# Two more tiles of every sixteen supers fetched row by row, on ScalarE and SP, in a graph layer on one core

## The edit

ScalarE now fetches the eighth tile of one super in sixteen, SP that of another, and each half of that of a third: 192 rows each, twelve to every super, where ScalarE alone fetched 128 rows, ten to a super. ScalarE places one row ahead of the Exp, six behind it, two between the two copies of the carry and three behind them; before it was three, three and four. `x` is copied into one table with Q, so that SP loads a window of both with one DMA per half, four windows deep, and loads the window numbers into registers four supers at a time. VectorE makes the messages of a super ahead of the add of `x` and of the shifts, where they came behind.

```diff
-ROW_SLOT, ROW_TILE = 14, TILES - 1
-ROWS = 10
-ROW_TURNS = -(-P // ROWS)
+ACT_SLOT, SP_SLOT, SHARED_SLOT, ROW_TILE = 14, 12, 1, TILES - 1
+SHARED = P // 2
+ROWS = 12
+ROW_TURNS, SHARED_TURN = -(-P // ROWS), P // ROWS
+QX = 4
...
-STORE_LAG = 4
+STORE_LAG = QX
+assert ROWS * UNROLL == P + SHARED and SHARED_TURN < ROW_TURNS < UNROLL
...
         def looped_tiles(k):
-            return [t for t in range(TILES) if k != ROW_SLOT or t != ROW_TILE]
-
-        def load_row_idx(eng, first_edge):
-            rows = src[bass.ds(first_edge + GROUP, GROUP)].rearrange("(o p g) -> o p g", o=1, g=G)[:, :, G - 1]
+            return [t for t in range(TILES) if k not in (ACT_SLOT, SP_SLOT, SHARED_SLOT) or t != ROW_TILE]
+
+        def load_row_idx(eng, first_edge, numbers, loaded, rows=slice(0, P)):
+            nodes = src[bass.ds(first_edge + GROUP, GROUP)].rearrange("(o p g) -> o p g", o=1, g=G)[:, rows, G - 1]
             with nc.allow_non_contiguous_dma("the sources of one tile"):
-                eng.dma_start(row_idx[:], rows).then_inc(row_idx_loaded, 16)
-
-        def row_numbers(eng, engine, i, k, loads):
-            sup, row = UNROLL * i + ROW_SLOT, ROWS * k
-            if k == 0:
-                eng.wait_ge(row_idx_loaded, 16 * loads)
-                eng.sem_inc(fetch_begun, 1)
-                eng.wait_ge(msg_done, sup - UNROLL + 1)
-                eng.sem_inc(fetch_begun, 1)
+                eng.dma_start(numbers, nodes).then_inc(loaded, 16)
+
+        def row_numbers(engine, numbers, row, end):
             return nc.values_load_multi_w_load_instructions(
-                row_idx[:, row:min(row + ROWS, P)], engines=(engine,), min_val=0, max_val=N - 1,
+                numbers[:, row:end], engines=(engine,), min_val=0, max_val=N - 1,
                 skip_runtime_bounds_check_because="src holds row numbers of x")[1]
 
-        def fetch_rows(eng, k, nodes, part_of):
-            row = ROWS * k
-            for r in range(part_of[0], min(part_of[1], len(nodes))):
-                eng.dma_start(kv[ROW_SLOT][row + r:row + r + 1, ROW_TILE, :], kv_table[bass.ds(nodes[r], 1), :]).then_inc(rows_fetched, 16)
+        def fetch_row(eng, slot, row, node, fetched):
+            eng.dma_start(kv[slot][row:row + 1, ROW_TILE, :], kv_table[bass.ds(node, 1), :]).then_inc(fetched, 16)
...
-            def load_q(base, s):
+            sp.dma_start(qx_table[:, F:2 * F], x).then_inc(x_copied, 16)
+
+            def load_window(base, k):
                 for half in range(HALVES):
-                    rows = slice(half * F, half * F + WINDOW)
-                    sp.dma_start(q_win[s][rows, half, :], q_table[bass.ds(base[half], WINDOW), :]).then_inc(q_loaded[s], 16)
-
-            def load_x(base, s):
-                for half in range(HALVES):
-                    sp.dma_start(x_win[s][half * WINDOW:(half + 1) * WINDOW, :], x[bass.ds(base[half], WINDOW), :]).then_inc(x_win_loaded[s], 16)
-
-            def window_bases(sup):
-                return nc.values_load_multi_w_load_instructions(
-                    base_i[0:1, bass.ds(HALVES * sup, HALVES)], engines=(mybir.EngineType.SP,), min_val=0, max_val=N - WINDOW,
+                    rows = slice(half * WINDOW, (half + 1) * WINDOW)
+                    sp.dma_start(qx_win[k % QX][rows, half::HALVES - half, :],
+                                 qx_table[bass.ds(base[half], WINDOW), :].rearrange("n (a f) -> n a f", f=F)).then_inc(qx_loaded[k % QX], 16)
+
+            def window_bases(sup, supers):
+                numbers = nc.values_load_multi_w_load_instructions(
+                    base_i[0:1, bass.ds(HALVES * sup, HALVES * supers)], engines=(mybir.EngineType.SP,), min_val=0, max_val=N - WINDOW,
                     skip_runtime_bounds_check_because="clamped to 0 .. N - WINDOW on VectorE")[1]
+                return [numbers[HALVES * n:HALVES * (n + 1)] for n in range(supers)]
...
-            def loads(sup, k, store, first=False):
-                s = k % 2
-                if store:
-                    done = window_bases(sup - STORE_LAG)
-                    store_window(sup - STORE_LAG, s, 0, done[0], first)
-                base = window_bases(sup)
-                sp.wait_ge(qe_done, sup - 1)
-                load_q(base, s)
-                if store:
-                    store_window(sup - STORE_LAG, s, 1, done[1], first)
-                sp.wait_ge(win_added, sup - 1)
-                load_x(base, s)
+            def loads(sup, k, bases, first=False):
+
+                if k % QX == 0:
+                    if k - QX in bases:
+                        bases.update(zip(range(k, k + QX), window_bases(sup, QX)))
+                    else:
+                        bases.update(zip(range(k - QX, k + QX), window_bases(sup - QX, 2 * QX)))
+                store_window(sup - STORE_LAG, k % 2, 0, bases[k - STORE_LAG][0], first)
+                load_window(bases[k], k)
+                store_window(sup - STORE_LAG, k % 2, 1, bases[k - STORE_LAG][1], first)
+
+            def fetch(i, k, numbers=row_idx_sp, first=0, end=P + SHARED):
+                row, last = max(ROWS * k, first), min(ROWS * (k + 1), end)
+                if row >= last:
+                    return
+                if k == 0:
+                    sp.wait_ge(sp_idx_loaded, 16 * i)
+                    sp.sem_inc(sp_fetch_begun, 1)
+                    sp.wait_ge(msg_done, UNROLL * (i - 1) + SP_SLOT + 1)
+                    sp.sem_inc(sp_fetch_begun, 1)
+                if k == SHARED_TURN and last > P:
+                    sp.wait_ge(shared_idx_sp_loaded, 16 * i + 16)
+                    sp.sem_inc(sp_fetch_begun, 1)
+                    sp.wait_ge(msg_done, UNROLL * i + SHARED_SLOT + 1)
+                    sp.sem_inc(sp_fetch_begun, 1)
+                nodes = row_numbers(mybir.EngineType.SP, numbers, row, last)
+                for r, node in enumerate(nodes, row):
+                    if r < P:
+                        fetch_row(sp, SP_SLOT, r, node, sp_rows_fetched)
+                    else:
+                        fetch_row(sp, SHARED_SLOT, r - P, node, sp_shared_fetched)
+
+            def load_shared_idx(sup):
+                load_row_idx(sp, sup * SUPER, row_idx_sp[:, P:], shared_idx_sp_loaded, slice(0, SHARED))
...
                 with sp.Fori(1, NITER - 1) as i:
+                    bases = dict()
                     for k in range(UNROLL):
-                        loads(UNROLL * i + k, k, True)
+                        loads(UNROLL * i + k, k, bases)
+                        fetch(i, k)
+                        if k == 0:
+                            load_shared_idx(UNROLL * (i + 1) + SHARED_SLOT)
+                        if k == ROW_TURNS:
+                            load_row_idx(sp, (UNROLL * (i + 1) + SP_SLOT) * SUPER, row_idx_sp[:, 0:P], sp_idx_loaded)
...
-            def carry_on(sup):
-                for half in range(HALVES):
-                    act.wait_ge(win_summed, HALVES * sup + half + 1)
-                    rows = slice(half * WINDOW, (half + 1) * WINDOW)
-                    nc.scalar.copy(carry[rows, :], win_ps[rows, :]).then_inc(carried, 1)
-
-            ROW_PARTS = [(0, 3), (3, 6), (6, ROWS)]
+            def carry_on(sup, half):
+                act.wait_ge(win_summed, HALVES * sup + half + 1)
+                rows = slice(half * WINDOW, (half + 1) * WINDOW)
+                nc.scalar.copy(carry[rows, :], win_ps[rows, :]).then_inc(carried, 1)
+
+            ROW_PARTS = [(0, 1), (1, 7), (7, 9), (9, ROWS)]
+
+            def fetch_numbers(i, k, numbers=row_idx, first=0, end=P + SHARED):
+                row, last = max(ROWS * k, first), min(ROWS * (k + 1), end)
+                if row >= last:
+                    return []
+                if k == 0:
+                    act.wait_ge(row_idx_loaded, 16 * i)
+                    act.sem_inc(fetch_begun, 1)
+                    act.wait_ge(msg_done, UNROLL * (i - 1) + ACT_SLOT + 1)
+                    act.sem_inc(fetch_begun, 1)
+                if k == SHARED_TURN and last > P:
+                    act.wait_ge(shared_idx_loaded, 16 * i + 16)
+                    act.sem_inc(fetch_begun, 1)
+                    act.wait_ge(msg_done, UNROLL * i + SHARED_SLOT + 1)
+                    act.sem_inc(fetch_begun, 1)
+                return list(enumerate(row_numbers(mybir.EngineType.Activation, numbers, row, last), row))
+
+            def fetch(nodes, part):
+                for r, node in nodes[ROW_PARTS[part][0]:ROW_PARTS[part][1]]:
+                    if r < P:
+                        fetch_row(act, ACT_SLOT, r, node, rows_fetched)
+                    else:
+                        fetch_row(act, SHARED_SLOT, SHARED + r - P, node, shared_fetched)
...
                 with act.Fori(1, NITER - 1) as i:
                     for k in range(UNROLL):
                         turned(UNROLL * i + k, k, True)
-                        nodes = row_numbers(act, mybir.EngineType.Activation, i, k, i) if k < ROW_TURNS else []
```

(179 more changed lines are left out.)

## What the kernel has to compute

```python
h = jnp.maximum(_layernorm(x, axis=-1), 0.0)
Qh = (h @ WQ + bQ).reshape(n, H, D)
Kh = (h @ WK + bK).reshape(n, H, D)
Vh = (h @ WV + bV).reshape(n, H, D)
Eh = (edge_attr @ WE + bE).reshape(-1, H, D)
score = Kh[src] * Qh[dst] * inv_sqrt_d * Eh
score = jnp.exp(jnp.clip(score.sum(-1, keepdims=True), -5.0, 5.0))
msg = Vh[src] * score
wV = jax.ops.segment_sum(msg, dst, num_segments=n)
x = x + wV.reshape(n, H * D)
```

## The kernel as it stood

| what | value |
|---|---|
| time, median of 3 (lowest to highest) | 2073.64 us (2073.13 to 2075.58) |
| the profiled execution: its time, its span | 2075.46 us, 2073.5 us |
| GpSimd busy | 1559.0 us, 75% |
| TensorE matmuls busy; weight loads | 1531.4 us, 74%; 1250.0 us, 60% |
| VectorE busy | 1028.7 us, 50% |
| ScalarE busy | 427.8 us, 21% |
| granted TensorE clock, mean share of full speed | 0.799 |

### Its profile

How to read it: one execution, slowest core, us unless ns; L and a number is a source line. 1 busy time by engine, 2 the same in 40 slices (tenths; PEclk the granted TensorE clock), 3 DMA queues, 4 the chain that set the end, 5 groups by cost and what they waited for, 6 DMA issues and landing times.

```text
span 2073.5 us, 39939 instructions
## 1 busy us (share of the span) xinstructions
PE 1531.4 (74%) x9945; PEld 1250.0 (60%) x9945; DVE 1028.7 (50%) x2276; ACT 427.8 (21%) x1154; POOL 1559.0 (75%) x1660
## 2 busy tenths in 40 slices
PE   6987867777777777777777686776777767667676
PEld 4666656566666555666555565665656656556565
DVE  6766654544545445445445444444444444444444
ACT  3332212221222212112112111111211111112111
POOL 7777777777777777777777777777777777777776
PEclk9998988877778888779878767668776777877876
DMA  8623333333333333333333333333333333333332
GB/s 184 151 75 102 107 91 95 97 90 93 94 95 94 95 89 96 94 89 101 89 94 95 89 88 91 92 89 88 89 93 89 88 89 93 90 88 88 95 89 64
DMA packets 246638, 197.25 MB, mean 95 GB/s; under 512 B 151527, under 2 KB 218683, under 8 KB 246397
## 3 DMA queue, kind: packets, MB, share of 16 engines
q0 software_dynamic: 52768, 105.55, 19.5%
q10 hardware_dynamic: 62584, 55.47, 9.1%
q1 hardware_dynamic: 131170, 35.08, 7.5%
HBM read 179.48 MB, written 16.42 MB: 94 GB/s over the span
## 4 chain that ended last, share of the span: by engine, by line
POOL 45%; issue 19%; PE 15%; ACTq 7%; DVE 6%; ACT 2%; DMA 2%; SPq 1%; POOLq 1%; DVEq 0%
POOL acc L469 34%; POOL kv L469 12%; ACTq L323 4%; PE wide L1183 2%; PE bank_pair L1074 2%; PE wide L1192 2%; PE bank_pair L1133 2%; ACTq L316 2%; PE bank_pair L1168 2%; DVE msg L913 2%; DMA out<-out_win 1%; PE wide L1193 1%; PE bank_pair L1071 1%; PE wide L1185 1%; DVE prod L896 1%
## 5 line engine op out<-in xcount | busy, mean ns | idle before, releaser
L469 POOL DMA_INDIRECT acc<-kv_table,idx_slot x1184 | 1117.5, 944 | 361.0 <-issue 356.1
L469 POOL DMA_INDIRECT kv<-kv_table,idx_slot x381 | 359.5, 944 | 116.2 <-issue 115.9
L1183 PE MATMUL wide<-msg,onehot 128*64 128x64 f32 x1664 | 169.6, 257 | 344.7 <-DVE msg L913 323.9
L1183 PEld LDWEIGHTS wide<-msg,onehot 128*64 128x64 f32 x1664 | 138.2, 164 | 388.2 <-issue 333.7
L1133 PE MATMUL bank_pair<-w_edge,attrT 128*128 128x128 f32 x1664 | 318.8, 350 | 0.0
L1133 PEld LDWEIGHTS bank_pair<-w_edge,attrT 128*128 128x128 f32 x1664 | 270.1, 246 | 64.0 <-issue 64.0
L933 DVE TENSOR_TENSOR out_win<-wide,x_win 128x64 f32<-128x64 f32 x207 | 46.5, 224 | 495.2 <-ACT carry L605 234.4
L1168 PE MATMUL bank_pair<-q_win,onehotT 128*128 128x128 f32 x1664 | 291.4, 334 | 0.0
L1168 PEld LDWEIGHTS bank_pair<-q_win,onehotT 128*128 128x128 f32 x1664 | 275.2, 250 | 0.0
L1130 PE MATMUL bank_pair<-b,ones 3*128 3x512 bf16 x208 | 97.5, 469 | 165.0 <-ACT attrT L585 155.5
L605 ACT COPY carry<-wide 64x64 f32<-64x64 f32 x414 | 85.3, 206 | 628.4 <-PE wide L1185 427.8
(11 more groups left out here) (116 smaller groups left out, 1466.4 us busy)
## 6 DMA issues: line engine op xcount, KB each, us to landing
attr<-in_edge_attr ACTq DMA_DIRECT2D x207, 256.0 KB
acc<-kv_table ACTq DMA_DIRECT2D x1536, 0.5 KB
acc<-kv_table,idx_slot POOLq DMA_INDIRECT x1188
q_win<-q_table SPq DMA_DIRECT2D x416, 16.0 KB
x_win<-in_x SPq DMA_DIRECT2D x416, 16.0 KB
out<-out_win SPq DMA_DIRECT2D x416, 16.0 KB
kv<-kv_table,idx_slot POOLq DMA_INDIRECT x381
kv_table<-kvq_out SPq DMA_DIRECT2D x10, 560.0 KB
```

What stands on the lines that cost most here:

```text
L469: pool.indirect_dma_start(kv[k][:, t, :], None, kv_table, bass.IndirectOffsetOnAxis(idx_slot[k][:, t:t + 1], 0)).then_inc(kv_gathered[k], 16)
L1183: last = nc.tensor.matmul(win_ps[lower, :], onehot[k % HOT][:, g, 0, :], msg[k % 2][:, g, 0, :], start=g == 0, stop=first and g == G - 1)
```

## A guess before measuring

GpSimd was taken to set the pace: 2073.6 us less 30 us for 24 gathers gave a floor of 2043.6 us, if the others kept up. The forecast was 2046 us, between 2038 and 2090.

## Measured

The kernel now needs 3.5% more time.

The changed kernel takes 2145.4 us (median of 4, 2139.62 to 2153.56) against 2073.75: a ratio of 1.035, 95% interval 1.031 to 1.038. It is slower. GpSimd did save its 24 gathers, but no longer sets the end.

The account below looks back on a forecast made before the run.

Parts of the forecast that it names:

- GpSimd's saving: On GpSimd's stream: 24 fewer indirect gathers at 1.25 us each take 30 us off the path to the end.
- ScalarE, TensorE and VectorE keep up: In the other engines' loop: 9.1 to 9.4 us a super, under GpSimd's 9.75, so they do not set the end.
- one row ahead of the Exp delays it less than three did: On ScalarE: one row instead of three ahead of the Exp, which had waited 3.58 and 2.21 us on issue.
- The add of `x` behind the messages: On VectorE: the add and two shifts, about 0.75 us, move between Exp and the sums, about eating ScalarE's gain.
- SP's stores, window loads and twelve rows: On SP: this work should need about 9 us a super, with little to spare.
- The bar: GpSimd's new pace, 9.75 us a super, which the other engines had to stay under.
- The strongest way to the other side: ScalarE, VectorE, TensorE loop: 0.75 us not paid back, 10.0 us a super, end at some 2210 us; slower given 0.24.

## Looking back

### Why the prediction was wrong

The prediction was 2046 us, a gain of 28 us; the kernel took 2145.4 us, a loss of 72. The main cause: SP, which never held the kernel before, got twelve row fetches to a super and became the slowest loop, 9.9 us a super. With SP's rows left out and all else as changed, the kernel took 2045.45 us; with ScalarE's rows left out instead, 2164.49 us.

- **GpSimd's saving, 24 gathers at 1.25 us or 30 us: right.** Its stream ended near 2033 us, and with SP's rows left out the whole kernel took 28 us less than before.
- **ScalarE, TensorE and VectorE keep up: right as far as they themselves go, and the size was off to the safe side.** The prediction reckoned 9.1 to 9.4 us a super for them. With SP's rows left out they took 7.8 us from 300 to 500 us, where the kernel before took 9.05 (257 and 221 VectorE instructions in the 200 us). The reason given, that one row ahead of the Exp delays it less than three did, agrees with the Exp's waits for ScalarE's own issuing in this stretch: 50.9 us, 3.6 at the longest, before, and 30.1 us, 1.4 at the longest, then. But the window loads had changed too, and the granted clock was 0.94 against 0.81; no run separates the three. The add of `x` behind the messages was feared to cost 0.75 us and cost about 0.2 (7.6 us a super with it ahead).
- **SP's stores, window loads and twelve rows in "about 9 us, with little to spare": the step that failed.** SP's loop measured 9.19 us in a plain super and 9.89 us on average over fourteen, one turn of the loop included. A plain super alone comes near 9 us; what comes once in four supers or once in sixteen is on top: the window numbers, the turn of the loop (13.42 us for that round), the sources of the next tiles, and the wait for a store to land. A term without rows behind it was taken as holding.
- **The bar itself was too high: 9.75 us, GpSimd's pace.** The other engines also have to make up GpSimd's head start. At 9.93 us a super the 1842 us from 300 to 2142 hold 186 supers; to do these by GpSimd's end near 2033 us they would need (2033 - 300) / 186 = 9.3 us. That is why the run with the add of `x` put back ahead of the messages, at 9.74 us a super, just GpSimd's pace, still took 2121.71 us. So 9 us had 0.3 us to spare, and not 0.75.
- **The strongest way to the other side named the wrong loop.** It put the danger in the add and the shifts on the way from Exp to the sums, at 10.0 us a super and 2210 us. The pace came out at nearly that by coincidence, on another engine: with the order undone alone the kernel still took 2121.71 us, 2.4% over before. Its sum also took 191 supers as left at 300 us; with the 186 that were, 10.0 us would give 2160.

The line behind the 9.05 us, the engines of the kernel before from 300 to 500 us (busy us and instructions of PE, PEld, DVE, ACT and POOL, then clock, DMA share, GB/s):

```profile
300.00:500.00 200.00, 147.64 (x1011) 122.45 (x1012) 98.97 (x221) 40.03 (x111) 151.02 (x161) 0.81 0.36 94
```

A better sum for SP could have begun from the trace of the kernel before. These are SP's own waits there from 300 to 1500 us:

```profile
SPq L370 <- DVE out_win L933: 475.2, 125, 6.8
SPq L384 <- DMA out<-out_win: 14.0, 42, 0.6
```

They leave 711 us of work in 130 supers (1301 VectorE instructions), about 5.5 us a super. With at most 9.3 us to a super, twelve rows and their numbers had 3.8 us of room, and what the new window loads would save. With SP's rows left out SP had about 3.6 us of work, so these saved 1.9 us: 5.7 us of room in all, where the rows and their numbers took 6.0.

The lower granted clock of TensorE, 0.72 against 0.80 before, does not explain the loss: SP waited for nothing but its own stores, 24.1 of the 1200 us from 300 to 1500. With SP's rows left out the clock was 0.74 from 600 to 900 us, and that kernel kept GpSimd's pace there.

### What to carry to other kernels

An engine that shows no busy time can be full: add up its issues, register loads, branches and waits over a whole turn of the loop, not over one plain round, before giving it work; its waits in the trace of before bound what it can still take. Where a producer starts ahead, compare the consumer's pace with what is needed to catch up by the end, not with the producer's pace.

The Trainium skill, "DMA: Bandwidth & Descriptors", section "Issuing engines are not separate DMA queues", says that issuing on several engines saves only the time that a sequencer takes to initiate transfers, usually small beside the transfer. Here, with a row at a time, that time was not small: 0.39 us a row on SP, 4.63 us of the 9.9 us a super.

### What was not expected of the hardware

Taking work from ScalarE made the kernel slower (2164.49 against 2145.4 us), and so did moving the add of `x` behind the messages (2145.4 against 2121.71). In all three kernels SP sets the pace, and they differ in how long SP's second store of a super waits for the first to land. In the traces this goes with whether the first store (16 KB) leaves beside ScalarE's 256 KB load of edge features. SP's and ScalarE's lines of the timeline of the changed kernel:

```profile
1009.66 0.52 SPq L383 DMA_DIRECT2D out<-out_win  x1
...
1010.81 0.40 ACTq L299 DMA_DIRECT2D attr<-in_edge_attr  x1
...
1011.93 0.52 SPq L383 DMA_DIRECT2D out<-out_win  x1
...
1018.76 0.41 ACTq L299 DMA_DIRECT2D attr<-in_edge_attr  x1
...
1018.83 0.53 SPq L383 DMA_DIRECT2D out<-out_win  x1
...
1019.56 1.71 SPq L367 DMA_DIRECT2D qx_win<-qx_table  x2
...
1022.09 0.53 SPq L383 DMA_DIRECT2D out<-out_win  x1
```

Where the load is issued 1.15 us behind the store, the second store follows the first after 2.27 us; where it is issued 0.07 us ahead of it, after 3.26 us. From 300 to 1500 us the mean from the first store to the second is 2.52 us in the changed kernel, 2.33 with the add of `x` ahead, and 2.62 without ScalarE's rows. Within one kernel the same shows: in the changed one the load leaves between 1 us ahead of the store and 0.2 us behind it in 21 of 114 supers, with a mean of 3.09 us there and 2.39 in the others. Without ScalarE's rows it does so in 59 of 115 (2.89 and 2.33 us), and with the add of `x` ahead in none of 117. As an estimate, 0.19 us in 186 supers would be 35 us, where 24 were measured, and 0.10 us 19, as measured. The collision was read from the times and was not tried by itself.
